# A selective scan on one core: who makes the first product with B, in what order the late steps are issued, and which engine makes one product with C

## What was changed

Three things. First, the product dBu of step 0 is made by VectorE and not by GpSimd; TensorE spreads B for it with a new matrix `first_b` into PSUM bank 0 (`c_mm` becomes `spread_mm`, and counts one more), and the write of B and C to DRAM is issued between the two halves of the transfers of u. The skip product (`dg` times u) moves from `add_up(0)` to a place ahead of the loop. Second, in the chunks 0 and 1 the spread of C that follows step 13 is issued in step 13 ahead of the z product and the GCN product, and not with the sum of step 13 a step later; ScalarE's copy of the adjacency product moves from the end of step 13 to between the two decays that step 14 issues. Third, step 6 of every eight is added to GpSimd's steps in the last chunk. As the last three steps of all stay on VectorE, that is one product with C, that of step 54 (step 62 is one of the last three).

```diff
+        first_b = dgt[0:2 * STATES, :]
...
-            return k % 8 in POOLS and k < STEPS - 3
+            return k % 8 in (POOLS if k < STEPS - STATES else POOLS + (6,)) and k < STEPS - 3
...
         def spreads_to(k):
-            return sum(spreads(i) for i in range(k + 1))
+            return 1 + sum(spreads(i) for i in range(k + 1))
...
+        def early(k):
+            return k % STATES == 13 and k // STATES < NCH - 2 and spread_after(k) is not None
...
             for c in range(NCH):
                 if c == 0:
-                    for b in range(DI):
-                        sp.wait_ge(u_ready, b + 1)
-                        by_blocks(sp, u, du2[0], slice(b, b + 1), du2_in[b])
+                    sp.wait_ge(u_ready, 1)
+                    by_blocks(sp, u, du2[0], slice(0, 1), du2_in[0])
                 sp.wait_ge(dbc_ev, c + 1)
                 sp.dma_start(b_dram[c], dbc[0:2 * STATES, :]).then_inc(b_out, 16)
+                if c == 0:
+                    sp.wait_ge(u_ready, 2)
+                    by_blocks(sp, u, du2[0], slice(1, 2), du2_in[1])
...
+            pool.wait_ge(l2_x, 4)
+            nc.gpsimd.memset(first_b, 0.0).then_inc(sel_ready, 1)
+            pool.wait_ge(sel_ready, 7)
+            by_half = first_b.rearrange("p (s m) -> p s m", s=2)
+            nc.gpsimd.affine_select(out=by_half, in_=by_half, compare_op=ALU.not_equal, fill=1.0, base=0,
+                                    pattern=[[-1, 2], [0, HALF]], channel_multiplier=1).then_inc(sel_ready, 1)
...
-                if k < 2:
-                    pool.wait_ge(du_second if k else du_first, 2)
+                if k == 1:
+                    pool.wait_ge(du_second, 2)
...
-                if k % 4 == 0:
+                if k == 1 or k and k % 4 == 0:
                     pool.wait_ge(b_in[group % 2], 32 * (group // 2 + 1))
...
-            for k in range(3):
+            for k in range(1, 3):
                 make_dbu(k)
...
             def chunk_after(c, n):
-                if n == 13:
-                    a_copy(c, 1)
-                elif n == 14:
+                if n == 14:
                     relu(c, 1)
...
                         decay(j)
+                    if n == 14 and j == 2 * k + 3 and c < NCH - 2:
+                        a_copy(c + 2, 1)
...
                     if c:
                         pe.wait_ge(skip_mm, c + 1)
-                    else:
-                        pe.wait_ge(dt_ready, dt_count(0, 3))
-                        for b in range(DI):
-                            m = nc.tensor.matmul(PS[:, 2 + b, :], dg[:, b, :], u[:, b, :], start=True, stop=False,
-                                                 skip_group_check=True)
-                        m.then_inc(skip_mm, 1)
...
             for q in range(4):
                 dt_product(0, q, FIRST_DT[q])
-            pe.wait_ge(sel_ready, 6)
+                if q == 1:
+                    pe.wait_ge(sel_ready, 8)
+                    nc.tensor.matmul(PS[:, 0, :], first_b, dbc[0:2 * STATES, :], start=True, stop=True).then_inc(spread_mm, 1)
...
             spread(next(k for k in range(STEPS) if spreads(k)))
+            pe.wait_ge(dt_ready, dt_count(0, 3))
+            for b in range(DI):
+                m = nc.tensor.matmul(PS[:, 2 + b, :], dg[:, b, :], u[:, b, :], start=True, stop=False, skip_group_check=True)
+            m.then_inc(skip_mm, 1)
             for k in range(STEPS):
                 c, n = k // STATES, k % STATES
                 for i in sums_at(k):
                     after = spread_after(i)
-                    if after is not None:
+                    if after is not None and not early(i):
                         spread(after)
                     add_up(i)
...
+                if early(k):
+                    spread(spread_after(k))
                 this_chunk(c, n)
                 if c < NCH - 2:
                     chunk_after(c + 2, n)
...
             for q in range(4):
                 softplus(0, q, FIRST_DT[q])
+                if q == 3:
+                    dve.wait_ge(du_first, 2)
+                    dve.wait_ge(spread_mm, 1)
+                    nc.vector.tensor_tensor(dbu[0], PS[:, 0, :].unsqueeze(1).to_broadcast([P, DI, CH]), du2[0][:, 0:2, :],
+                                            ALU.mult).then_inc(dbu_ready, 1)
+                    dve.wait_ge(dbu_ready, 1)
```

More of the change, by code:

```diff
@@ L207, in gnn_program @@
         da_ready, dbu_ready, scan_done, state_saved = sem("da_ready"), sem("dbu_ready"), sem("scan_done"), sem("state_saved")
-        c_mm, hcd_ready, hcp_ready = sem("c_mm"), sem("hcd_ready"), sem("hcp_ready")
+        spread_mm, hcd_ready, hcp_ready = sem("spread_mm"), sem("hcd_ready"), sem("hcp_ready")
         o_off = sem("o_off")
@@ L700, in piece @@
                     if c >= 2:
-                        act.wait_ge(c_mm, spreads_to(STATES * (c - 1) - 1))
+                        act.wait_ge(spread_mm, spreads_to(STATES * (c - 1) - 1))
                 act_copy(pieces[c % 2][0:96, :], PS[0:96, bank, :]).then_inc(piece_ev, 1)
@@ L1073, in spread @@
                 nc.tensor.matmul(PS[:, 4, :], sel[:, pair_of(k), :], pieces[c % 2][0:96, :], start=True,
-                                 stop=True).then_inc(c_mm, 1)
+                                 stop=True).then_inc(spread_mm, 1)
             def add_up(k):
@@ L1447, in weigh @@
                 dve.wait_ge(scan_done, 2 * (k + 1))
-                dve.wait_ge(c_mm, spreads_to(k))
+                dve.wait_ge(spread_mm, spreads_to(k))
                 own = dve_before(k)
```

## The computation

```python
h = jax.nn.relu(adj @ x @ gcn_w + gcn_b)
mu = h.mean(-1, keepdims=True)
var = h.var(-1, keepdims=True)
h = (h - mu) * lax.rsqrt(var + EPS) * ln_g + ln_b
# _mamba(h, ...): D_INNER = 256, D_STATE = 16, L = 2048
xz = h @ w_in
xc, z = (xz[:, :D_INNER], xz[:, D_INNER:])
...
u = jax.nn.silu(xconv)
dbc = u @ w_xp
dt = jax.nn.softplus(dbc[:, :DT_RANK] @ w_dt + b_dt)
B = dbc[:, DT_RANK:DT_RANK + D_STATE]
C = dbc[:, DT_RANK + D_STATE:]
A = -jnp.exp(A_log)
dA = jnp.exp(dt[:, :, None] * A[None])
dBu = dt[:, :, None] * B[:, None, :] * u[:, :, None]
def step(hst, inp):
    dAt, dBut, Ct = inp
    hst = dAt * hst + dBut
    return (hst, hst @ Ct)
_, ys = lax.scan(step, jnp.zeros((D_INNER, D_STATE), h.dtype), (dA, dBu, C))
y = ys + u * D_skip
y = y * jax.nn.silu(z)
return y @ w_out
```

## The kernel as it stood

| | before |
|---|---|
| median of 3 runs | 908.51 us (904.83 to 913.0) |
| profiled execution: time / span | 904.49 us / 902.7 us |
| TensorE busy | 809.1 us (90%) |
| VectorE busy | 693.8 us (77%) |
| ScalarE busy | 513.9 us (57%) |
| GpSimd busy | 231.4 us (26%) |
| first scan starts, last scan ends | 653.71 us, 889.5 us |
| scans: 128, mean of one | 1.26 us (96 with a carried state), 1.21 us (32 without) |
| products dBu on GpSimd: 64, mean of one | 2.36 us |
| products with C: 40 on VectorE, 24 (18 and 6 in the two groups of shapes) on GpSimd | 1.20 us, 2.35 us |

### Its profile

The page is one execution under the profiler, slowest core; times in us unless marked ns, Lnnn a source line. Parts: engine busy times, 40 slices in busy tenths (PEclk is TensorE's granted clock), DMA queues, the critical chain, the costliest instruction groups (busy, mean ns, idle before and its releaser), DMA issues. The chain is left out here.

```text
span 902.7 us, 11854 instructions
## 1 busy us (share of the span) xinstructions
PE 809.1 (90%) x4174; PEld 513.7 (57%) x4174; DVE 693.8 (77%) x994; ACT 513.9 (57%) x818; POOL 231.4 (26%) x133
## 2 busy tenths in 40 slices
PE   6999988999999999999889989989979889887565
PEld 6655537888888888874445549984323233231211
DVE  3986889999999999806962127976397799899997
ACT  2754537777777777743521126533656567676671
POOL 4000000000000000000000010001298889888992
PEclk8999998999999999999989988999979999896776
DMA  8689986220220221029610000000332615516310
GB/s 288 222 310 336 348 285 261 95 94 0 93 93 8 85 93 45 3 75 423 250 27 1 1 1 1 1 2 23 74 105 72 141 47 124 127 48 154 90 47 12
DMA packets 39104, 101.67 MB, mean 113 GB/s; under 512 B 6257, under 2 KB 11258, under 8 KB 32530
## 3 DMA queue, kind: packets, MB, share of 16 engines
q1 hardware_dynamic: 38498, 100.83, 33.9%
q10 hardware_dynamic: 560, 0.27, 0.1%
HBM read 75.61 MB, written 18.14 MB: 104 GB/s over the span
## 5 line engine op out<-in xcount | busy, mean ns | idle before, releaser
L1889 PE MATMUL PS<-big 128*128 128x256 f32 x768 | 194.5, 385 | 3.8 <-ACT big L1719 3.7
L221 PE MATMUL PS<-ident,big 128*128 128x128 f32 x1123 | 158.9, 281 | 25.0 <-DMA big<-in_L_gnn_weight 6.7
L221 PEld LDWEIGHTS PS<-ident,big 128*128 128x128 f32 x1123 | 137.3, 146 | 50.3 <-issue 22.6
L472 POOL TENSOR_TENSOR big<-big 128x1024 f32<-128x1024 f32 x64 | 150.0, 2362 | 14.4 <-DVE big L1442 9.0
L1889 PEld LDWEIGHTS PS<-big 128*128 128x128 f32 x768 | 133.7, 191 | 22.1 <-ACT big L1719 7.5
L1719 ACT ACTIVATE big<-PS 128x512 f32<-128x512 f32 x192 | 105.0, 598 | 58.4 <-PE PS L221 57.5
L433 POOL MEMSET big<- 128x16 f32 x1 | 0.1, 130 | 517.7 <-PE PS L841 517.7
L1442 DVE TENSOR_TENSOR_SCAN big<-PS,stripes,big 128x512 f32<-128x512 f32 x96 | 116.7, 1262 | 5.9 <-ACT PS L735 4.5
L2088 DVE SCALAR_TENSOR_TENSOR big<-big,rz 128x2048 f32<-128x2048 f32 x48 | 112.7, 2350 | 0.9
L2066 DVE CUSTOM_DVE_ANT_0 big<-big 128x2048 f32<-128x2048 bf16 x48 | 109.7, 2289 | 0.1
L1709 ACT ACTIVATE big<-big,ymin 128x2048 f32<-128x2048 f32 x48 | 96.3, 2006 | 15.1 <-DVE ymin L2066 14.8
(11 more groups left out here) (217 smaller groups left out, 973.3 us busy)
## 6 DMA issues: line engine op xcount, KB each, us to landing
big<-in_adj SPq DMA_DIRECT2D x16, 2048.0 KB, 9.2
big<-at_dram SPq DMA_DIRECT2D x4, 4096.0 KB, 27.9
at_dram<-big SPq DMA_DIRECT2D x3, 4096.0 KB, 16.8
big<-b_dram SPq DMA_DIRECT2D x32, 256.0 KB, 4.2
big<-big SPq DMA_DIRECT2D x24, 256.0 KB, 4.1
big<-b_dram SPq DMA_DIRECT2D x36, 128.0 KB, 3.9
at_dram<-big SPq DMA_DIRECT2D x1, 3072.0 KB, 18.6
big<-e_dram SPq DMA_DIRECT2D x3, 1024.0 KB, 6.8
```

The costliest lines, as they stand in the source:

```text
L221: return nc.tensor.transpose(PS[:, bank, col:col + P], src, ident[:])
L472: nc.gpsimd.tensor_tensor(dbu[k % 3], du2[c % 2][:, 2 * (n % 2):2 * (n % 2) + 2, :], bb[group % 2][:, pair_of(k) % 2, :].unsqueeze(1).to_b ...
L1889: m = nc.tensor.matmul(PS[:, 4 + k // 3, 0:256], hw[:, jt, h, :], qt[v % 4][:, 256 * c:256 * c + 256], start=(h == 0 and jt == 0), stop=(h ...
```

## On the chip

Run time went down by 0.52%.

| | before | after |
|---|---|---|
| median of 10 runs | 908.50 us (904.83 to 913.44) | 902.84 us (898.72 to 907.45) |
| ratio after / before | | 0.9948, 95% interval 0.9922 to 0.9973 |
| profiled execution: span | 902.7 us | 898.8 us |
| first softplus to end of the last scan | 245.58 us | 238.15 us |

The kernel is 0.5% faster by the ratio, which is 4.7 us, or 2.5 to 7.1 us by its interval; the two medians differ by 5.7 us. Inside the stage that was changed, from the start of the first softplus to the end of the last scan, the profiled executions differ by 7.43 us. The two spans differ by 3.9 us only, because the first softplus starts at 643.95 us before and at 647.48 us after. So the stages are compared from that softplus on.

A forecast was written before the change was run, and what follows sets the result against it. The prediction took VectorE to set the pace in the last stage, the scan. Its terms, -0.8, -3.0 and +1.0, sum to -2.8 us; it forecast 905.5 us, range 901 to 910.

The forecast's parts named there:

- first step: Start of the scan stage: first scan and GpSimd's later products about 1.0 us earlier, partly lost at the layernorm; -0.8 us.
- late steps: Late steps of two chunks: VectorE's waits for decay and spread go, the GCN product limits the gain; 1.5 each, -3.0 us.
- last chunk: Last chunk, step 54's product moved to GpSimd: it gains 2.35 us with 0.83 spare, so the last scan comes later; +1.0 us.

## Afterwards

### Why the prediction was right, and which term was wrong

The prediction gave 905.5 us (its sum of -2.8 us gives 905.7), and the measured median is 902.84, inside the range of 901 to 910. The direction and the range came out, but the sum held only half of the 5.7 us by which the medians differ. Two of its three terms held in the trace; the first, for the part of the change around the first step, was far too small.

**The main cause of the gain is the skip product, which the prediction left out.** It counted the first step as -0.8 us: the first scan earlier, part of it waited away at the layernorm, as TensorE would be one product (0.9 us) later. The size was near (the first scan 1.26 us earlier, and 1.03 left at the layernorm), the reason for the loss was not. The spread of B stands beside the first dt products in the trace, starting at 644.38 and 644.37 us, TensorE ended these 0.58 us after the start of the first softplus and 0.59 before, and the layernorm waited for nothing; the 0.2 us went to GpSimd, for whose product the second scan waited 0.22 us. But the same part of the diff moves the skip product, dg times u, from the first sum to a place ahead of the loop, and no term priced that. With this move alone the kernel took 903.13 us beside 908.47 (ratio 0.9934, 0.9918 to 0.9951), and the trace shows 3.94 us less in the first chunk (3.40 of it in the wait below, 0.54 in a wait just ahead of it); the whole change with the skip product put back has a scan stage 3.03 us longer.

The mechanism is a wait of VectorE in step 7, 4.10 us before and 0.68 after. ScalarE issues the decay of step 7 behind the next chunk's u, u waits for TensorE's convolution, and the convolution stood behind the skip product. TensorE came to it from 3.97 us without work, at a granted clock of 0.50, so that the skip product took 3.62 us and the sum behind it 1.80; at the high clock these take 1.88 and 1.08.

Moved, the product fills the idle time (3.23 us in the changed kernel, most of it at 0.50), and the transposes and the sum behind it run in 0.68 and 1.08 us. Two things change with it, the clock that the next chunk's work finds and the place of the product in TensorE's order. With four matmuls merely added in that idle time, and nothing moved, the work behind them found the high clock, the wait fell to 1.88 us and the kernel took 904.91 us. In one execution of the whole change without the extra product for GpSimd, the product was moved and the clock stayed at 0.50 through the sum (1.98 us), and the wait fell to 1.76 us. So either alone takes about two thirds of the 3.4 us, and both together all of it. The Trainium skill, in "TensorE: Matmul & The Clock Gate", section "Why this matters for your kernels", warns against idle gaps between bursts of matmuls because the clock falls to half in them; the trace of the kernel before agrees, 0.50 in the stretch of 659 to 667 us, the first 4 us of it idle.

What the profile of before showed of this was the longest wait of a scan in the stage, 4.10 us for ScalarE, which itself had waited 3.86 us for TensorE's convolution. The prediction's step from the diff to the sum took the parts by their names and not by each moved instruction.

**The late steps held.** The prediction counted -3.0 us, 1.5 in each of two chunks: the waits for decay (1.67) and spread (1.89) both go, but the layernorm is then held by the GCN product. Measured is 1.7 in each, 3.4 us, and the new wait for the relu is 1.72 and 2.01 us. The GCN product was put 0.5 us later; it ends 4.93 us after the start of the scan that precedes it in the second chunk and 4.71 before, so 0.2 later, which is the difference. With this order alone the kernel took 903.23 us (ratio 0.9949, 0.993 to 0.9968).

**The last chunk held.** The prediction counted +1.0 us: one product more, 2.35 us, on a GpSimd with 0.83 us to spare, against 1.19 us less on a VectorE that wasn't the one to wait for. Measured in the trace are +1.0 to +1.3 us, as a wait of 1.04 us for GpSimd's product. It fell three steps ahead of the last scan, where the prediction had put it at the last scan itself. Without this part the kernel took 898.48 us (ratio 0.9908, 0.9877 to 0.9939), so this part of the change works against the rest; by the times the cost would be larger than by the traces, and that was not settled. The Trainium skill, in "Trainium Architecture — The Big Picture", section "The five engines, in one table", calls GpSimd 2x slower than VectorE in streaming elementwise work; here the same product took 2.35 and 1.20 us, so the trace agrees.

**The sum.** By the trace: first step -1.0, skip product -3.9, late steps -3.4, last chunk +1.3, and -0.4 in the third chunk, together the -7.4 us of the stage. The -0.4 can't be laid to the change: that stretch took 57.41 us before, 57.03 in the changed kernel and 57.43 in the same kernel without the extra product for GpSimd, whose program is the same there; 0.25 us of it is a wait for a sum of TensorE that only some executions have. The medians give -5.7, and the interval of the ratio, -2.5 to -7.1, just misses the trace's figure. A single pair of executions is the weaker measure of the whole: the step-7 wait alone was anywhere from 3.24 to 4.10 us in four kernels that leave the skip product in its old place. The single moves don't add up by their medians either: -5.3 for the skip product, -5.2 for the late steps and -1.7 for the first step make more than the -9.8 of all three together. That these gaps are chance was not shown.

### What to carry to other kernels

Go through a diff instruction by instruction and ask of each moved one what stood behind it on its engine; the largest gain can lie in a line that no name of the change speaks of. Independent TensorE work is worth moving into a stretch in which TensorE idles ahead of a critical burst, as it leaves the queue of the burst and can bring the clock up for it (here it did in two of three traced executions with the product moved). Before an engine gets more work in order to relieve another, add up the gaps that it has left in that very stage (0.83 us here, against 2.35).

### What the runs showed of the hardware

- Adding four matmuls whose result nothing reads made the kernel 3.6 us faster by the medians (ratio 0.9967, 0.9953 to 0.9981).
- When the clock comes up after a gap differs between executions. Behind a similar gap (3.97, 3.88 and 4.09 us) and with the same instructions, the sum that follows the skip product took 1.80 us in the kernel before, 1.26 with B spread by TensorE alone and 1.08 with the order of the late steps alone, and VectorE's waits ahead of and in step 7, taken together, were 4.85, 4.29 and 3.24 us. Even in the whole change without its third part, where the skip product had been moved, the clock was at 0.50 for the sum (1.98 us), and the wait in step 7 was 1.76 us and not 0.68.
- In the trace of the changed kernel a matmul of 32x512 (the spread of B) and one of 9x512 (a dt product) start at 644.38 and 644.37 us and take 0.69 us each, so the spread of B made TensorE no later.
- The start of the first scan varies where B is fetched through DRAM: it started 9.76, 9.75, 9.26 and 8.94 us after the first softplus in four kernels that fetch B that way, and 8.50 or 8.51 us in all four that spread it with TensorE. GpSimd's first product, which waits for B, started 6.99, 6.90, 6.45 and 6.13 us after that softplus. In the last two it had started before VectorE's product dt times u (128x512), and that took 2.51 and 2.19 us, beside 0.69 us in the others, and ended about 0.55 us after GpSimd's product; so there the scan was held by that product too.
